# A two-layer gated cross-attention and expert kernel: reordered first steps, resident up weights copied by ScalarE, and products on a zero tile at four places

## The chip, the cores and the metric

The kernel runs on one core of a Trainium2 chip. The core has TensorE (matrix products, results in PSUM), VectorE, ScalarE (activations), GpSimd, and SyncE, which here only issues DMAs. The metric is the device time of one execution in microseconds. Before the change it is 467.69 us, the median of three runs (467.26 to 471.31).

## The reference

Two layers work on `x` (4 batches, 512 tokens, 128 channels) with a context of 77 rows per batch. Each adds a cross-attention of 16 heads of width 8, times tanh of a gate, and then a mixture of 8 experts (128 to 512 to 128 channels, gelu, the best 2 per token), times tanh of a gate:

```python
x = x + tanh(g_xattn[0]) * xattn0(layernorm(x), ctx)
x = x + tanh(g_ffn[0])   * ffn0(layernorm(x))
x = x + tanh(g_xattn[1]) * xattn1(layernorm(x), ctx, positions, mask)
x = x + tanh(g_ffn[1])   * ffn1(layernorm(x))
# ffn: probs = softmax(x @ router); the 2 best experts of each token;
#      out = sum over them of prob * (gelu(x @ w1[e] + b1[e]) @ w2[e] + b2[e])
```

## The kernel before

Every engine has its program written out by hand, in order, with semaphores between them; nothing is scheduled by a tool. What stands in an engine's program is done in that order, and an instruction that waits holds everything behind it on its engine.

**Attention.** The 2048 tokens are done in 8 units of 256 tokens, two to a batch. For a unit TensorE makes scores (`scores`, L963) from which VectorE takes maxima, turns the maxima (`turn_maxima`, L977), makes the scores once more with keys on the partitions (`flipped`, L998 and L1000), which ScalarE exponentiates (L705), multiplies by the values (`values`, L1019) and makes the output and the router's logits (L1085). The keys and queries are in three parts of 32 rows in one tile `qaug` of 128 rows. For batch 0 TensorE makes the three parts itself (`q_first`, L922). For batches 1 to 3 it makes one product (`q_product`, L930), ScalarE and VectorE halve it in `qhi` and `qlo` (L679, L1313), and SyncE spreads it by 12 DMAs per batch (`spread_q`, L403). The rows of batch 0 are normalised by VectorE with seeds from ScalarE; those of batches 1 to 3 of layer 0 by GpSimd (`finish_norm`, L276 to L288), once VectorE has done `guess(b)`. TensorE transposes them (`xn_turn`, L915).

**Dispatch.** GpSimd scatters each token's row twice into a list in device memory sorted by expert (`xd`, L586), which SyncE has cleared by zeros (L425, L427). VectorE makes a table of 39 slots: each is 128 rows of one expert (`soff`).

**Experts.** For each slot s TensorE transposes 128 rows (`x_turn`, L1186), multiplies by the up weights (`up`, L1195), VectorE adds a bias (L1588), ScalarE does the gelu (L848), TensorE multiplies by the down weights (`down`, L1205), VectorE adds a bias (L1603) and GpSimd scatters the result to `yd` (L610). TensorE's order in step s is transpose s+3, up s+2, down s. The down weights of all experts are resident in `W2` (2 MB, one DMA per layer). The up weights with both biases come by one DMA per slot (L452, `arenaA<-in_w1b`, 128 x 644), the rows by another (L459, `arenaA<-xd`). Their places depend on the slot's expert, so SyncE reads offsets into registers, four at a time, for the weights and for the rows separately (L444). There are buffers for 6 slots of weights and 8 of rows.

**Between the layers.** SyncE loads the results (`arenaA<-yd`), ScalarE weights them (`weighted`, L862, L863), VectorE and GpSimd add them to `x`; then attention 1 begins.

## Time and profile before

| | before |
|---|---|
| median of the runs | 467.69 us |
| the profiled execution's own time | 468.7 us |
| its span | 466.9 us |
| busy: TensorE, VectorE, ScalarE, GpSimd | 353.9, 310.5, 193.9, 177.2 us |
| TensorE's mean granted clock | 0.91 of full |
| moved by DMA | 61.5 MB |
| first attention, up to the last scatter's issue | 0 to 135.6 us |
| first row load of the experts, layer 0 and 1 | 140.4 and 359.7 us |
| last transpose of the experts, layer 0 and 1 | 222.1 and 442.4 us |

Time in the profile is counted from the span's start, in microseconds. The stages follow each other with little overlap, so a stage's length is read from the start of one instruction to that of another. A product of four-byte data is shown as two records.

### The profile page before, as it was taken

The numbers are of one execution on the slowest core, as the hardware profiler recorded it, in microseconds if no ns is written. First come the engines' busy times: TensorE is split into PE (matmuls) and PEld (weight loads), VectorE is DVE, ScalarE is ACT, GpSimd is POOL, SyncE is SP. The second block draws the span as 40 slices with busy tenths as digits, with TensorE's granted clock in tenths as the row PEclk, the third lists the DMA queues.
The fourth block names the chain that finished last, engine by engine and source line by source line (L and its number), as shares of the span: only waits on it lengthen the run. The fifth ranks groups of instructions, "written<-read, shape, count | busy, mean of one in ns | idle before, by whom it ended". The sixth has DMA issues, their size and how long they took to land.

```text
span 466.9 us, 10469 instructions
## 1 busy us (share of the span) xinstructions
PE 353.9 (76%) x3114; PEld 291.1 (62%) x3114; DVE 310.5 (67%) x1106; ACT 193.9 (42%) x379; POOL 177.2 (38%) x213
## 2 busy tenths in 40 slices
PE   4596987999607999989507899999930998898930
PEld 3474754667307898879504667777610897888930
DVE  1876676688664668868365867788783566566636
ACT  6545566445322354223264454545441232232314
POOL 6636511334550445635402001344363154444440
PEclk9889999999956999999958999999975899999985
DMA  5503931344145677767192113230114567776717
GB/s 169 101 2 82 159 63 42 92 115 193 41 122 153 184 203 225 221 196 233 45 351 52 46 34 83 64 84 30 32 40 153 138 202 204 214 203 193 232 49 228
DMA packets 60424, 61.54 MB, mean 132 GB/s; under 512 B 19580, under 2 KB 44690, under 8 KB 59954
## 3 DMA queue, kind: packets, MB, share of 16 engines
q1 hardware_dynamic: 55360, 51.95, 41.1%
q0 software_dynamic: 4544, 8.44, 5.1%
q8 instruction: 28, 0.46, 0.4%
q10 hardware_dynamic: 466, 0.49, 0.3%
q14 instruction: 26, 0.21, 0.1%
HBM read 44.97 MB, written 11.71 MB: 121 GB/s over the span
## 4 chain that ended last, share of the span: by engine, by line
PE 40%; SPq 20%; DMA 13%; DVE 8%; issue 8%; ACT 7%; POOL 4%; POOLq 0%; DVEq 0%; ACTq 0%
PE PS L1195 7%; PE PS L1019 7%; DMA arenaA<-in_w1b 6%; SPq L444 6%; PE PS L1205 5%; PE PS L998 4%; POOL xd L586 4%; PE PS L963 3%; SPq L459 3%; PE PS L1000 3%; SPq L403 3%; SPq L452 2%; DMA xd<-XR,dest 2%; DMA arenaA<-yd 2%; PE PS L1085 2%
## 5 line engine op out<-in xcount | busy, mean ns | idle before, releaser
L610 POOL DMA_INDIRECT yd<-arenaB,sidx x78 | 80.2, 1029 | 110.0 <-DVE arenaB L1603 99.6
L586 POOL DMA_INDIRECT xd<-XR,dest x64 | 61.7, 964 | 128.6 <-ACT XR L739 113.3
L848 ACT ACTIVATE arenaB<-arenaB 128x512 f32<-128x512 f32 x78 | 49.0, 630 | 126.1 <-DVE arenaB L1588 123.4
L1195 PE MATMUL PS<-arenaB,arenaA 128*128 128x128 f32 x624 | 87.6, 285 | 12.2 <-DMA arenaA<-in_w1b 10.8
L1195 PEld LDWEIGHTS PS<-arenaB,arenaA 128*128 128x128 f32 x624 | 78.8, 198 | 17.4 <-DVE arenaB L1581 8.8
L1588 DVE TENSOR_TENSOR arenaB<-PS,arenaA 128x512 f32<-128x512 f32 x78 | 53.8, 690 | 48.6 <-PE PS L1195 48.3
L1205 PE MATMUL PS<-W,arenaB 128*128 x624 | 82.3, 275 | 0.1
L1205 PEld LDWEIGHTS PS<-W,arenaB 128*128 128x128 f32 x624 | 75.8, 192 | 0.3 <-issue 0.3
L1322 DVE TENSOR_REDUCE mx<-PS 128x8 f32<-128x616 f32 x64 | 49.3, 794 | 21.0 <-PE PS L963 11.6
L998 PE MATMUL PS<-qaug,kaug 128*103 128x256 f32 x192 | 54.2, 308 | 2.6 <-ACT arenaB L705 1.2
L1000 PE MATMUL PS<-NM,sel 128*103 128x256 f32 x192 | 49.1, 282 | 0.0
L963 PE MATMUL PS<-kaug,qaug 128*128 128x308 f32 x128 | 40.1, 388 | 7.0 <-DVE qaug L1304 5.0
L1186 PE MATMUL PS<-cst,arenaA 128*128 128x128 f32 x78 | 22.3, 288 | 29.4 <-DMA arenaA<-xd 29.4
L705 ACT ACTIVATE arenaB<-PS 103x512 f32<-103x512 f32 x48 | 28.1, 592 | 29.6 <-PE PS L1000 27.2
L705 ACT ACTIVATE arenaA<-PS 103x512 f32<-103x512 f32 x48 | 28.0, 591 | 29.4 <-PE PS L1000 29.2
L998 PEld LDWEIGHTS PS<-qaug,kaug 128*103 128x103 f32 x192 | 32.7, 170 | 6.4 <-ACT arenaB L705 1.8
L1000 PEld LDWEIGHTS PS<-NM,sel 128*103 128x103 f32 x192 | 32.4, 169 | 0.0
L1581 DVE COPY arenaB<-PS 128x128 f32<-128x128 f32 x78 | 22.0, 282 | 14.8 <-PE PS L1186 14.1
L963 PEld LDWEIGHTS PS<-kaug,qaug 128*128 128x128 f32 x128 | 23.8, 204 | 12.6 <-DVE qaug L1304 5.8
L1186 PEld LDWEIGHTS PS<-cst,arenaA 128*128 128x128 f32 x78 | 11.6, 148 | 30.4 <-issue 28.6
L1336 DVE RECIPROCAL arenaB<-PS 128x256 f32<-128x256 f32 x16 | 28.0, 1751 | 3.3 <-PE PS L1019 3.1
L1603 DVE TENSOR_TENSOR arenaB<-PS,arenaA 128x128 f32<-128x128 f32 x78 | 22.6, 290 | 1.7 <-PE PS L1205 1.7
(183 smaller groups left out, 548.9 us busy)
## 6 DMA issues: line engine op xcount, KB each, us to landing
arenaA<-in_w1b SPq DMA_DIRECT2D x78, 322.0 KB, 3.8
arenaA<-xd SPq DMA_DIRECT2D x78, 64.5 KB, 2.9
qaug<-arenaA SPq DMA_DIRECT2D x72, 64.0 KB
W<-in_w SPq DMA_DIRECT2D x2, 2048.0 KB, 10.7
arenaA<-yd SPq DMA_DIRECT2D x16, 256.0 KB, 4.5
yd<-arenaB,sidx POOLq DMA_INDIRECT x78
xd<-zeros SPq DMA_DIRECT2D x2, 516.0 KB, 8.9
X<-in_x SPq DMA_DIRECT2D x4, 256.0 KB, 4.2
```

Of the source, the lines that this page charges most:

```text
L586: pool.indirect_dma_start(xd, bass.IndirectOffsetOnAxis(ap=dest[:, t, k:k + 1], axis=0), XR[:, t, k, :], None).then_inc(sem(f"xd_in{l}"), 16)
L610: pool.indirect_dma_start(yd[l], bass.IndirectOffsetOnAxis(ap=sidx[:, s:s + 1], axis=0), Yb[:, s % 4, :], None, bounds_check=TOPK * B * Q - 1,
L705: act.activation(PTs[(u + l) % 2][:, 2 * k:2 * k + 2, :], bank(4 + (FILLS * u + k) % 2)[0:CH, 0:2 * W2Q].rearrange("p (m q) -> p m q", m=2 ...
L848: act.activation(ge[:, s % 4, :], hb[:, s % 2, :], ACT.Gelu_apprx_tanh)\
L963: last = pe.matmul(bank(g)[:, 0:GK], qaug[:, b % 2, g, at:at + P], kaug[:, l, B * g + b, 0:GK], start=True, stop=(l == 0))
L998: pe.matmul(to, kaug[:, l, B * g + b, CH * c:CH * c + CH], qaug[:, b % 2, g, at:at + W2Q], start=True, stop=False)
L1000: last = pe.matmul(to, sel[:, g, CH * c:CH * c + CH], NM[:, W2Q * u:W2Q * u + W2Q], start=False, stop=True)
L1186: pe.transpose(bank(s % 2)[:, 0:P], XS[:, s % RING, 0:D], ident).then_inc(sem("xT_ps"), 1)
L1195: last = pe.matmul(bank(2 + s % 2)[:, P * n:P * n + P], WS[:, s % WRING, P * n:P * n + P], XT[:, s % 2, :], start=True, stop=True)
L1205: last = pe.matmul(bank(6 + s % 2)[:, 0:D], ge[:, s % 4, P * n:P * n + P], W2[:, bass.ds(at[s] + n * D, D)], start=(n == 0), stop=(n == FC ...
L1322: dve.tensor_reduce(m, s, AX.X, ALU.max).then_inc(sem("max"), 1)
L1588: dve.tensor_tensor(hb[:, s % 2, :].rearrange("p (n q) -> p n q", n=FC), bank(2 + s % 2).rearrange("p (n q) -> p n q", n=FC), WS[:, s % WR ...
```

## The change

It has four parts.

1. **Layout and transfers.** The tile `arenaA` grows: behind 6 row buffers (8 before) and 6 buffers for the biases alone (132 columns instead of 644) come 3 buffers `UP` of 512 columns and `W1`, the up weights of all 8 experts of a layer (2 MB, one DMA per layer, `up_weights`). SyncE issues it when the values of unit 6 (layer 0) or 7 (layer 1) are done. The load per slot, 128 x 132 from `bb`, stays on SyncE, now behind the slot's row load.
2. **Copies.** ScalarE copies the up weights of a slot from `W1` to `UP` (`copy_up`), three slots ahead, behind the gelu. It reads the offsets into registers, four at a time. TensorE's up product waits for the copy.
3. **First steps.** Several steps of the beginning and of the step between the layers stand elsewhere in the programs of all five engines.
4. **Products on a zero tile.** `keep_awake` issues 20 or 16 products of 256 bf16 columns of `zeros`, whose result is not used: at the start, at the start of attention 1 once batch 0 of `x` is done, and ahead of the experts of each layer once all rows are scattered.

```diff
-SW = F + FC + D
+SW = FC + D
+CRING = 3
-RING = 8
+RING = 6
-        arenaA = sb("arenaA", [P, 6144])
+        arenaA = sb("arenaA", [P, RING * ROW + WRING * SW + CRING * F + E * F])
@@ sync
+            def up_weights(l):
+                sp.wait_ge(sem(f"qa_in{l}"), 16 * 3 * G * (B - 1))
+                sp.wait_ge(sem("o_ps"), UNITS * (l + 1) - 1 + l)
+                sp.dma_start(W1, w1[l]).then_inc(sem("w1_in"), 16)
...
                 for s in range(RING, SLOTS):
-                    load_weights(s - RING + WRING)
                     load_rows(s)
+                    load_weights(s)
...
-                for s in range(SLOTS - RING + WRING, SLOTS):
-                    load_weights(s)
@@ gpsimd
-            pool.memset(vbd[:, :, :, :, :], 0.0).then_inc(sem("vbd_zero"), 1)
...
+            pool.memset(qaug[96:128, 0, :, :].bitcast(F32), 0.0).then_inc(sem("rows_zero"), 1)
...
+            finish_norm(TPB, TPB, "xn_pool")
+            apart("xn_pool", 1)
             pool.memset(onesb[:, :], 1.0).then_inc(sem("ones_ready"), 1)
@@ scalar
-            act.wait_ge(sem("zero_ready"), 2)
-            for g in range(G):
-                act.activation(qaug[96:128, 0, g, :], zeros[96:128, 0:1].to_broadcast([32, Q]), ACT.Copy)\
-                   .then_inc(sem("q_zero"), 1)
...
                     xnT_copy(1, 0)
                     first_seed(2, TPB, TPB)
+                    weighted(0, 2)
                     q_high_first(1, 0)
...
+                def copy_up(s):
+                    if s % 4 == 0:
+                        n = min(4, SLOTS - s)
+                        held[0] = nc.values_load_multi_w_load_instructions(
+                            soff[0:1, 0, s:s + n], engines=[mybir.EngineType.Activation], min_val=0,
+                            max_val=(E - 1) * F)[1]
+                    act.activation(UP[:, s % CRING, :], W1[:, bass.ds(held[0][s % 4], F)], ACT.Copy)\
+                       .then_inc(sem("copied"), 1)
...
+                    if s + CRING < SLOTS:
+                        copy_up(s + CRING)
@@ tensor
+            def keep_awake(count, to):
+                blank = zeros[:, 0:D].bitcast(BF16)
+                for _ in range(count):
+                    pe.matmul(to[:, 0:2 * D], blank[:, 0:P], blank, start=True, stop=True)
...
+                    keep_awake(20, bank(7))
...
+                if l:
+                    pe.wait_ge(sem("x_done0"), 1)
+                    keep_awake(16, bank(3))
                 xn_turn(l, 0)
                 if l == 0:
+                    pe.wait_ge(sem("w3_ready"), 2)
+                    k_product(1)
...
+                if l == 0:
+                    xn_turn(0, 1)
                 for u in range(UNITS):
...
-                    if l and u == 0:
-                        q_product(1, 1)
+                    if u == 0:
+                        q_product(l, 1)
...
+                pe.wait_ge(sem(f"xd_in{l}"), 16 * PAIRS)
+                keep_awake(16, bank(5))
...
-                    pe.wait_ge(sem(f"ws_in{s % WRING}"), staged(l, s))
+                    pe.wait_ge(sem("copied"), SLOTS * l + s + 1)
@@ vector
-                    k_low(1)
                     guess(1)
+                    k_low(1)
...
+                if l == 0:
+                    guess(2)
                 for u in range(UNITS):
```

SyncE in the first attention, before: `vbd<-W` is the spreading of v, `qaug<-arenaA` that of q, 12 DMAs to a batch.

```order
L423 DMA box<-boxp 1x8x17 x2
L425 DMA xd<-zeros 128x8x129 [waits zero_ready]
L427 DMA xd<-zeros 1024x1x129
L429 DMA scratch<-in_mask 128x16x77
L430 DMA scratch<-in_posq 32x2048
L387 DMA vbd<-W 77x16x8 [waits vbd_zero,v_ready]
```
```order
L387 DMA vbd<-W 77x16x8
L403 DMA qaug<-arenaA 32x512 [waits t_ps,qhi_ready0]
L403 DMA qaug<-arenaA 32x512 x7
L403 DMA qaug<-arenaA 32x512 [waits qlo_ready0]
L403 DMA qaug<-arenaA 32x512 x3
L495 DMA kaug<-scratch 1x4x77 [waits kconst_ready,kbias_ready]
```

And now, from the second spread of q on:

```order
L406 DMA qaug<-arenaA 32x512 [waits t_ps,qhi_ready0]
L406 DMA qaug<-arenaA 32x512 x7
L406 DMA qaug<-arenaA 32x512 [waits qlo_ready0]
L406 DMA qaug<-arenaA 32x512 x3
L487 DMA xd<-zeros 128x8x129 [waits zero_ready]
L489 DMA xd<-zeros 1024x1x129
L491 DMA scratch<-in_mask 128x16x77
L492 DMA scratch<-in_posq 32x2048
L502 DMA kaug<-scratch 1x4x77 [waits kconst_ready,kbias_ready]
```

The clears, the mask and the positions moved from in front of the second spreading of v and of q to behind both; the third spreading of q is behind all of them in both kernels.

SyncE in the experts, now: two loads of four registers (`TENSOR_LOAD` and the 8 instructions behind it) for four slots, as before (there 128x644 from `in_w1b` stood where 128x132 stands).

```order
L446 TENSOR_LOAD soff
L446 ISA x8
L461 ISA [waits sid_ready,xT_ps]
L461 DMA arenaA<-xd 128x129
L446 TENSOR_LOAD soff
L446 ISA x8
L454 REGISTER_ALU [waits y_ready]
L454 DMA arenaA<-in_bb 128x132
```

ScalarE in the experts, now, where the gelu alone stood before: the copy of 128x512 behind each gelu (L882), and a register load for every fourth.

```order
L882 ACTIVATE arenaB<-arenaB 128x512 [waits h_ready]
L867 TENSOR_LOAD soff
L867 ISA x8
L870 ISA
L870 ACTIVATE arenaA<-arenaA 128x512
```

What moved here is only added: no step of ScalarE left the stage.

## Rows read from the trace of the kernel before

**Rows 1.** The page, part 5: line, engine, operation, count, busy and mean ns, idle before.

```profile
L1195 PE MATMUL PS<-arenaB,arenaA 128*128 128x128 f32 x624 | 87.6, 285 | 12.2 <-DMA arenaA<-in_w1b 10.8
```

**Rows 2.** SyncE in experts 0: timeline and chain (start, us), then waits (us, times, longest).

```profile
161.57 0.33 SPq L459 DMA_DIRECT2D arenaA<-xd  x1
...
169.79 0.33 SPq L459 DMA_DIRECT2D arenaA<-xd  x1
...
163.03 0.87 SPq L444
...
165.10 3.25 DMA arenaA<-in_w1b
...
SPq L452 <- DVE arenaB L1603: 1.7, 3, 1.1
```

**Rows 3.** Timeline of the experts, both layers: SyncE's first row loads, TensorE's transposes.

```profile
140.41 1.89 SPq L459 DMA_DIRECT2D arenaA<-xd  x4
142.50 0.80 PE L1186 MATMUL PS<-cst,arenaA 128*128 128x128 f32 x2 [13.71 <-DMA arenaA<-xd]
...
153.09 0.27 PE L1186 MATMUL PS<-cst,arenaA 128*128 128x128 f32 x1
...
154.99 0.27 PE L1186 MATMUL PS<-cst,arenaA 128*128 128x128 f32 x1
...
222.08 0.27 PE L1186 MATMUL PS<-cst,arenaA 128*128 128x128 f32 x1
...
359.70 1.88 SPq L459 DMA_DIRECT2D arenaA<-xd  x4
...
442.42 0.27 PE L1186 MATMUL PS<-cst,arenaA 128*128 128x128 f32 x1
```

**Rows 4.** Timeline of the first attention, VectorE and TensorE: start, us.

```profile
21.04 1.22 DVE L1304 TENSOR_TENSOR qaug<-PS,qaug 32x1024 fp32r<-32x1024 f32 x1
...
29.39 0.36 PE L998 MATMUL PS<-qaug,kaug 128*103 128x256 f32 x1 [0.47 <-ACT NM L693]
...
43.40 0.66 PE L915 MATMUL PS<-cst,XR 128*128 128x128 f32 x4 [3.04 <-POOL XR L288]
...
44.89 1.98 PE L930 MATMUL PS<-xnT,aw 128*128 128x512 f32 x2
...
69.75 1.10 PE L930 MATMUL PS<-xnT,aw 128*128 128x512 f32 x2
72.88 0.55 PE L963 MATMUL PS<-kaug,qaug 128*128 128x308 f32 x2 [2.03 <-DMA qaug<-arenaA]
...
95.79 0.44 PE L963 MATMUL PS<-kaug,qaug 128*128 128x308 f32 x2
```

**Rows 5.** Timeline of SyncE in the first attention: the three spreads of q.

```profile
35.42 7.57 SPq L403 DMA_DIRECT2D qaug<-arenaA  x12
...
62.54 8.83 SPq L403 DMA_DIRECT2D qaug<-arenaA  x12
...
81.88 7.59 SPq L403 DMA_DIRECT2D qaug<-arenaA  x12
```

**Rows 6.** Chain of both last scatters, and the scatters on the page (median to landing).

```profile
135.55 4.63 DMA xd<-XR,dest
...
354.23 5.31 DMA xd<-XR,dest
...
xd<-XR,dest POOLq DMA_INDIRECT x64, 2.5
```

**Rows 7.** Start of the second attention, timeline; DMA issues between 225 and 262 us.

```profile
245.93 4.58 PE L922 MATMUL PS<-xnT,wq 128*96 128x256 f32 x12 [2.96 <-ACT xnT L661]
...
252.19 0.38 PE L963 MATMUL PS<-kaug,qaug 128*128 128x308 f32 x1 [1.68 <-DVE qaug L1304]
...
qaug<-posd SPq DMA_DIRECT2D x2, 256.0 KB, 11.1
```

**Rows 8.** The page, part 5: the gelu.

```profile
L848 ACT ACTIVATE arenaB<-arenaB 128x512 f32<-128x512 f32 x78 | 49.0, 630 | 126.1 <-DVE arenaB L1588 123.4
```

More of the change, by code:

```diff
@@ L592, in dispatch @@
                     scatter_rows(l, u)
-            for b in range(1, B):
+            for b in range(2, B):
                 finish_norm(TPB * b, TPB, "xn_pool")
@@ L679, in q_high, with key_constants @@
                 act.activation(qhi, bank(7), ACT.Copy).then_inc(sem(f"qhi_ready{l}"), 1)
-            def key_constants(g):
+            def key_constants(g, j0, j1):
                 neg = cst[96:128, C_NEG:C_NEG + H].rearrange("p (g j) -> p g j", g=G)
                 kc = kheads[96:128, 1, :, :, :].rearrange("p (g b) j k -> p g b j k", g=G)
-                for j in range(JH):
+                for j in range(j0, j1):
                     last = act.activation(kc[:, g, :, j, :], neg[:, g, j:j + 1].unsqueeze(2).to_broadcast([32, B, KV]),
                                           ACT.Copy)
-                last.then_inc(sem("kconst_ready"), 1)
+                if j1 == JH:
+                    last.then_inc(sem("kconst_ready"), 1)
             def maxima(l, u):
@@ L754, in router_copies, with weighted @@
                    .then_inc(sem("rwc_ready"), 1)
+            def weighted(l, b):
+                if b == 0:
+                    act.wait_ge(sem("wk_ready"), l + 1)
+                act.wait_ge(sem(f"y_in{l}{b}"), 16 * TOPK)
+                for t in range(TPB * b, TPB * b + TPB):
+                    if l == 0 and b == B - 1:
+                        act.activation(Yin[:, 0, t, :], Yin[:, 0, t, :], ACT.Copy, scale=wk[:, 0, t:t + 1])
+                    last = act.activation(Yin[:, 1, t, :], Yin[:, 1, t, :], ACT.Copy, scale=wk[:, 1, t:t + 1])
+                last.then_inc(sem(f"y_weighted{l}"), 1)
             def attention(l):
@@ L842, in experts @@
             def experts(l):
+                held = {}
+                def copy_up(s):
[6 more added lines that the diff above has]
+                       .then_inc(sem("copied"), 1)
+                act.wait_ge(sem("soff_ready"), l + 1)
+                act.wait_ge(sem("w1_in"), 16 * (l + 1))
+                for s in range(CRING):
+                    copy_up(s)
                 for s in range(SLOTS):
@@ L853, in experts @@
                     act.preload_act_table_set("natural_log_exp_and_others")
-            def weighted(l, b):
-                if b == 0:
-                    act.wait_ge(sem("wk_ready"), l + 1)
-                act.wait_ge(sem(f"y_in{l}{b}"), 16 * TOPK)
-                for t in range(TPB * b, TPB * b + TPB):
-                    if l == 0 and b == B - 1:
-                        act.activation(Yin[:, 0, t, :], Yin[:, 0, t, :], ACT.Copy, scale=wk[:, 0, t:t + 1])
-                    last = act.activation(Yin[:, 1, t, :], Yin[:, 1, t, :], ACT.Copy, scale=wk[:, 1, t:t + 1])
-                last.then_inc(sem(f"y_weighted{l}"), 1)
             for l in range(LAYERS):
@@ L869, in _ @@
                 experts(l)
-                for b in range(B):
+                for b in range(B if l else 2):
                     weighted(l, b)
@@ L1109, in attention @@
                     pe.wait_ge(sem("kl_ready"), 3)
+                if l == 0:
+                    pe.wait_ge(sem("aw_in1"), 32)
+                    v_product(1)
+                    routed_outputs()
                 q_first(l, 1, (0, 1))
@@ L1441, in attention @@
                     last.then_inc(sem("kaug_ready"), 1)
+                    guess(1)
                     k_low(1)
-                    guess(1)
                 q_low_first(l, 0)
@@ L1460, in attention @@
                     if u == 0:
+                        q_low(l, 1)
                         if l == 0:
[L1462 to L1463 removed]
+                            guess(3)
                         else:
@@ L1479, in attention @@
                         if l == 0:
-                            guess(3)
+                            split_bias()
                     if u:
@@ L1687 @@
         "router": np.stack([a["L0_ffn_w_router"], T(a["L1_ffn_gate_w"])], 1),
-        "w1b": w1b,
+        "w1": np.stack([u.reshape(P, E * F) for u in ups]),
+        "bb": bb,
         "w2": w2,
```

113 lines of the change are left out of this document (52 added, 61 removed).

## The prediction

> **What bounds the kernel now.** I read the page first, then the waits of TensorE and of SyncE, then the timeline stage by stage. On the page the stall that one sees in the expert stages is a wait of TensorE for the up weights [rows 1]: 10.8 us in both stages, put down to the transfer. What a reader should ask is when those transfers were issued. The timeline of SyncE between two row loads four slots apart shows eight DMA issues and two register loads in 8.22 us, with no idle stretch; one load of four registers takes 0.87 us, and from its start at 163.03 to the next issue at 165.10 it is 2.07; twice that, and the eight issues take the other 4.1 us, 0.51 each. Over the whole first expert stage the queue waited 1.7 us for a buffer [rows 2]. TensorE, when nothing is late, needs 1.90 us a slot, 7.58 for four [rows 3]. So SyncE's queue sets the pace in the expert stages (2.06 us a slot at best), and the size of the transfers adds to it.
>
> The first attention has other limits: 3.0 us in which TensorE waits for rows that GpSimd normalises, the stretch behind it at TensorE's lower level (a product that takes 1.10 us at 69.75 takes 1.98 at 44.89), and 2.0 us at 72.88 for the queue that spreads q [rows 4]. That queue runs without a break from the first spread to the third [rows 5]. Between attention and experts the last scatter takes 4.63 and 5.31 us to land where the usual one takes 2.5 [rows 6]. At the start of the second attention TensorE waits for a copy that ScalarE makes late, then works at the lower level [rows 7].
>
> **The first steps (layer 0 up to the first flipped product).** The four zeroings leave ScalarE, so the seeds and the rows come about 2 us earlier. That is not 2 us for the kernel: the second k product now stands behind the transposes, ScalarE's second k copy and its two head copies stand before its first q copy, so by the order of its steps that copy stays where it is and ends near 19.2. VectorE's part of q began at 21.04 because `guess(1)` was in front of it [rows 4]; it can begin at 19.3: 1.75 us. The v product and `routed_outputs` go into TensorE's wait for q, 0.6 us off the path at the end, and score products at the higher level give 0.5. The 20 warming products run while TensorE waits for the constants; cover: 4 us of waiting. Sum 2.8 us, first flipped product at 26.6 for 29.39. Ends: 0 (GpSimd's `sel` copy now stands behind 7 us of `finish_norm`, which would make it 25.5 by my order of its steps, 1 us of slack) and 4.
>
> **The rest of the first attention.** `guess(2)` comes before the units, so GpSimd has the rows of batch 2 some 7 us after 28.6, before they are wanted at about 37: the 3.0 us stall and the slow stretch behind it (1.7) go. The second spread of q is moved ahead of the clearing of `xd`, the mask and the positions, and behind `spread_v(1)` only: the 2.0 us at 72.88 go. What is late next is the third spread. Everything that was moved is still in front of it: from the first spread's start to the third's end the queue worked for 54.05 us [rows 5] and will do so again. The first spread starts earlier, since q of batch 1 is now made after the first two flipped products: 2.8 us behind the first flipped product instead of 6.0, so at 29.4. The third then ends at 83.5, and 1.5 us later (as between the end of the second spread, 71.37, and the product at 72.88) the score product of unit 6 can start: 85.0 for 95.79. TensorE alone would be there at 81.3 (26.6 and the old distance of 66.4, less 11.7 for the stalls, the slow stretch, ScalarE's late exponents and the transposes that move ahead). I take the queue's 85.0, a gain of **10.8 us** with the first steps in it. Ends: 6 (the first q copy or the queue later than I place them) and 14.5 (TensorE's own time).
>
> **Attention to experts.** Behind the last scatter four weight loads of 322 KB were under way; now four of 66 KB are, and the 2 MB of up weights are issued when the last unit but one (layer 0) or the last (layer 1) has its values, over 15 us ahead, and end ahead of it. The scatter should take about its usual 2.5 us. In layer 1 all of that counts, 2.6 us; in layer 0 SyncE's own register load ends near 139.2, so 1.2 us count. Sum **3.8**; ends 0 (nothing of it) and 5.0 (both in full).
>
> **Experts.** The transfer per slot shrinks from 322 to 66 KB, but SyncE still issues two DMAs a slot and two register loads every four. I start at the first row load, 140.41 and 359.70 [rows 3]. Four rows, load, two biases, load, two rows, then slots 6 and 7 and a load: row 8 is issued 12.2 us later. Seven rounds of 8.22 bring row 36 to 69.7 us, row 38 to 73.8, and with the 2 us from issue to transpose at 142.50, transpose 38 to 75.8. It was 82.7 in layer 1 (442.42 less 359.70, where I count 6.4 of the difference of 6.9, since a few issues may still be held up), and 81.7 in layer 0, which also has the position transfer and its wait in the queue, about 1.1 and some waits behind the mask steps: I count 4.4 of 4.8. Everything behind transpose 38 is TensorE's own and stays. Sum **10.8**; ends 0 (no gain) and 18 (TensorE's pace). ScalarE gets a copy of 128x512 each slot. Its price is that of the gelu, which has the same shape and reads and writes the same memory: 0.63 [rows 8]; with a quarter of a register load, 0.52 (2.07 by four), its work is 1.78 us a slot, under 2.06. A gelu that waits behind a load and a copy (2.7 us) is some 1.4 us beyond its turn; the product that wants it comes 2.2 us after it at the earliest. So I price the copy at nothing; its cover is 0.3 us a slot.
>
> **The warming products** are 16 or 20 products of 256 two-byte columns. At the lower level two records of 512 four-byte columns take 1.98 us [rows 4], so one of these takes a quarter of one record, 0.25 at most, and 16 take 4 us. Ahead of the experts that is the 2.1 us in which rows are on their way and up to 1.9 more, and the first slots give about as much back, as they then run at the higher level. TensorE is ahead of SyncE until slot 9 in any case, so both are priced at nothing; if the cover goes (rival B), they still cancel. The Trainium skill, page "TensorE: Matmul & The Clock Gate", section "HAM oscillation — how this bites in real kernels", puts the penalty of a throttled stretch at half its length. By it the slow 4 us at the start of each expert stage would give back 2 us each and the time would be 4 us lower than my sum; the trace speaks against it here, since the queue of SyncE holds TensorE back from slot 9 on.
>
> **Start of the second attention.** Two weightings that stood between the transposes and ScalarE's copy are moved behind it, and TensorE is warm: copy at 243.0 for 245.2, q products in about 2 us for 3.7, scores possible at 248.7. But the positions' transfer was issued at 238.5 behind 2 MB of down weights and takes 11.1 us [rows 7], so they start at 249.8 for 252.19: **2.4 us**. Ends 0.5 (the weighting moved behind `maxima` now delays GpSimd's part of x and VectorE) and 3.5.
>
> **Sum**: 10.8 + 3.8 + 10.8 + 2.4 = 27.8 us. The profiled execution took 468.7 us (span 466.9), 1.0 above the median of 467.7: 440.9 by its own time, 439.9 by the median. I forecast **440 us**, 5.9% less.
>
> **The rivals.**
> *A. ScalarE becomes the pace of the experts.* It works 1.78 us a slot by my count; with 0.4 us more (register steps not seen on it before, the three position steps) it is at 2.15, the pace of before, and the 10.8 us are gone: 451. Speaks for it: in-order engine, gelu, copy and load in one queue. Against: the 2.2 us of slack.
> *B. The transfer was the bound, not the queue.* The page's row says so [rows 1]. Then TensorE runs at 1.90 a slot and transpose 38 comes 72.7 us behind the first row load, 3.1 to 4.2 sooner in each layer: 433. The Trainium skill, page "DMA: Bandwidth & Descriptors", section "Measured (HBM→SBUF, 128 partitions, SWDGE, issued from GpSimd)", asks for transfers of 1 MiB or more, which is what the one load of 2 MB does. Against it stands the round of 8.22 us without idle time [rows 2].
> *C. The first attention gives most back.* The third spread, or the copies of ScalarE around it, are later than I place them: gain 4 instead of 10.8, 447.
> *D. Slower than before.* ScalarE's step per slot decides everything from about 2.4 us: the copy is wanted by the up product, the gelu behind it by the down product, and TensorE waits for both. At 2.6 us a slot the experts last 78 times 0.54 us longer than I forecast, 42 us: 482. It needs a copy of 1.5 us, of which no row shows a sign.
> *E. The reorder does nothing* (another wait of the same size in its place) and the experts gain half: 458.
>
> **Chances**: forecast 0.46 (own range 434 to 446), A 0.14, B 0.12, C 0.16, D 0.05, E 0.07. Range for 8 in 10: 431 to 453, which takes in the forecast, B, C and A. What a measurement can tell from no change is about 1%: faster by more than that (under 463) 0.93, within 0.02, slower 0.05.
>
> **What would show it.** In the new profile: no wait for GpSimd's rows before unit 1; the second spread of q before the clears, and TensorE waiting for the third at about 83; scatter landing in 2.5 to 3 us; SyncE still issuing without a break in rounds of 8.2 us, TensorE's transposes 2.06 us apart on average and waits for `xd` rows where waits for weights were; ScalarE busy near 60% in the experts; no wait of the up product for the copy. The forecast is wrong if rounds of SyncE show idle time (B), if the gelu ends what TensorE waits for (A, D), or if score products of unit 6 start after 88 (C).

## The result

The changed kernel takes **458.7 us** (median of 4 runs, 454.5 to 461.6), the kernel before 469.5 beside it (467.3 to 472.1): ratio **0.973**, 95% interval 0.967 to 0.979. The ratio leaves out executions that took over 1.5% more than the fastest of their kernel; the medians hold all four. Forecast were 440 us, range 431 to 453. The direction was right, the size was not: the profiled execution took 457.0 us (span 455.2), 11.7 less than before where 27.8 were forecast.

Stage by stage, from the two traces (us; the third column is what the prediction gave the stage):

| stage | before | after | gain | forecast |
|---|---|---|---|---|
| start to the score product of unit 6 | 95.79 | 87.14 | 8.65 | 10.8 |
| from there to the first row load of the experts | 44.62 | 43.67 | 0.95 | 1.2 |
| first row load to transpose 38, layer 0 | 81.67 | 83.47 | **-1.80** | 4.4 |
| transpose 38 to the first score product of layer 1 | 30.11 | 27.34 | 2.77 | 2.4 |
| from there to the first row load, layer 1 | 107.51 | 107.52 | **-0.01** | 2.6 |
| first row load to transpose 38, layer 1 | 82.72 | 81.65 | 1.07 | 6.4 |
| the rest | 24.48 | 24.41 | 0.07 | 0 |
| sum | 466.9 | 455.2 | 11.7 | 27.8 |

Of the 16.1 us that are missing, 11.5 are in the two expert stages, 2.6 in the second attention, 2.2 in the first. The page after, part 5 (line, engine, operation, count, busy and mean ns, idle before); L1228 is the up product that was L1195 in [rows 1], L1219 the transpose, L870 ScalarE's copy, L882 the gelu of [rows 8], L908 the products on the zero tile:

```profile
L1228 PE MATMUL PS<-arenaB,arenaA 128*128 128x128 f32 x624 | 83.3, 277 | 2.3 <-DVE arenaB L1614 2.3
...
L882 ACT ACTIVATE arenaB<-arenaB 128x512 f32<-128x512 f32 x78 | 49.0, 628 | 68.5 <-DVE arenaB L1621 64.9
...
L870 ACT ACTIVATE arenaA<-arenaA 128x512 f32 x78 | 47.9, 619 | 13.2 <-issue 13.1
...
L908 PE MATMUL PS<-zeros 128*128 128x256 bf16 x68 | 14.8, 410 | 30.2 <-DMA xd<-XR,dest 19.4
...
L1219 PE MATMUL PS<-cst,arenaA 128*128 128x128 f32 x78 | 22.4, 289 | 12.7 <-DMA arenaA<-xd 12.7
```

The 10.8 us of waiting for the up weights [rows 1] are gone, and waits of 12.7 us for rows stand in their place (5.9 in layer 0, 6.8 in layer 1, all inside the stages). The copy costs ScalarE 0.62 us, as priced from the gelu. Where the rows were held up is seen in the timeline of SyncE, layer 0 (start, us; L461 rows, L454 biases), against the round of 8.22 in [rows 2]:

```profile
130.81 1.89 SPq L461 DMA_DIRECT2D arenaA<-xd  x4
134.81 0.84 SPq L454 DMA_DIRECT2D arenaA<-in_bb  x2
137.76 2.17 SPq L461 DMA_DIRECT2D arenaA<-xd  x3
140.11 0.33 SPq L454 DMA_DIRECT2D arenaA<-in_bb  x1
140.68 0.33 SPq L461 DMA_DIRECT2D arenaA<-xd  x1
142.77 0.33 SPq L454 DMA_DIRECT2D arenaA<-in_bb  x1
145.66 0.34 SPq L461 DMA_DIRECT2D arenaA<-xd  x1
...
184.69 0.33 SPq L461 DMA_DIRECT2D arenaA<-xd  x1
187.52 0.33 SPq L454 DMA_DIRECT2D arenaA<-in_bb  x1
190.04 0.33 SPq L461 DMA_DIRECT2D arenaA<-xd  x1
```

and in its waits for that stage (line, waited for, us, times, longest):

```profile
SPq L454 <- DVE arenaB L1636: 4.6, 3, 2.4
```

Row 8 is issued at 145.66, 14.9 us after the first row load; the prediction said 12.2. From row 8 to row 36 the queue took 61.8 us in layer 0 and 60.9 in layer 1; seven rounds of 8.22 are 57.5. Beside its register loads the queue now stands at bias loads that wait for a sum of VectorE (L1636): 142.77 is 2.1 us behind the row before it, 187.52 is 2.8 behind, where 0.51 is usual. TensorE shows the other side of it: its first and last transposes are at 132.61 and 214.28 (142.50 and 222.08 in [rows 3]), with this between:

```profile
132.61 0.33 PE L1219 MATMUL PS<-cst,arenaA 128*128 128x128 f32 x1
...
140.14 0.33 PE L1219 MATMUL PS<-cst,arenaA 128*128 128x128 f32 x1 [2.55 <-DMA arenaA<-xd]
...
214.28 0.27 PE L1219 MATMUL PS<-cst,arenaA 128*128 128x128 f32 x1
```

The other places, timeline (start, us), which answer to [rows 4], [rows 5] and [rows 7]: first steps, third spread, start of the second attention, start of the experts of layer 1.

```profile
19.85 1.02 ACT L678 ACTIVATE qaug<-PS 96x1024 fp32r<-96x1024 f32 x1
20.90 1.22 DVE L1337 TENSOR_TENSOR qaug<-PS,qaug 32x1024 fp32r<-32x1024 f32 x1 [1.26 <-ACT qaug L678]
26.14 1.35 DVE L1362 CAST HL<-mx 128x32 fp32r<-128x32 f32 x1
26.24 1.21 POOL L591 CAST sel<-arenaB 128x1236 fp32r<-128x1236 f32 x1
27.77 0.62 PE L1004 MATMUL PS<-cst,HL 128*32 128x128 f32 x4 [2.51 <-DVE HL L1363]
29.07 0.34 PE L1025 MATMUL PS<-qaug,kaug 128*103 128x256 f32 x1
...
77.05 8.63 SPq L406 DMA_DIRECT2D qaug<-arenaA  x12
87.14 0.55 PE L990 MATMUL PS<-kaug,qaug 128*128 128x308 f32 x2 [0.50 <-DMA qaug<-arenaA]
...
241.62 0.60 PE L990 MATMUL PS<-kaug,qaug 128*128 128x308 f32 x1 [3.32 <-DMA qaug<-posd]
...
349.12 3.57 PE L908 MATMUL PS<-zeros 128*128 128x256 bf16 x16 [10.43 <-DMA xd<-XR,dest]
352.48 0.64 PE L1219 MATMUL PS<-cst,arenaA 128*128 128x128 f32 x2
```

The first flipped product comes at 29.07, hardly earlier than 29.39 and not at 26.6. That it is earlier at all is not shown: in ten profiled kernels with exactly these first steps it comes at 29.03 to 30.66, in the three with the old ones at 28.86 to 29.39. From it to unit 6 the forecast holds to 0.3 us (58.1 for 58.4), limited by the third spread. The last scatter of layer 1, in the chain of waits, takes 2.43 us for the 5.31 of [rows 6]:

```profile
346.55 2.43 DMA xd<-XR,dest
```

### The profile page after: what moved, and what is told of

The parts are those of the page before. It is cut to its first block, busy times and chain, and to the rows that moved or that the text cites. A ratio compares the mean times of both kernels' runs of the same rounds, so it can differ in the third digit from the quotient of the medians.

```text
span 455.2 us, 10943 instructions
## 1 busy us (share of the span) xinstructions
PE 360.6 (79%) x3182; PEld 295.8 (65%) x3182; DVE 313.1 (69%) x1106; ACT 233.7 (51%) x453; POOL 180.0 (40%) x214
## 4 chain that ended last, share of the span: by engine, by line
PE 39%; SPq 25%; DMA 12%; DVE 8%; issue 7%; ACT 5%; POOL 2%; POOLq 0%; DVEq 0%
SPq L446 7%; PE PS L1228 7%; PE PS L1238 7%; PE PS L1046 6%; DMA arenaA<-xd 5%; SPq L406 5%; PE PS L1025 4%; PE PS L1027 3%; PE PS L990 3%; SPq L454 3%; SPq L461 3%; DMA qaug<-posd 3%; SPq L502 2%; PE PS L993 2%; PE PS L1112 2%
## 5 line engine op out<-in xcount | busy, mean ns | idle before, releaser
L1228 PE MATMUL PS<-arenaB,arenaA 128*128 128x128 f32 x624 | 83.3, 277 | 2.3 <-DVE arenaB L1614 2.3
L882 ACT ACTIVATE arenaB<-arenaB 128x512 f32<-128x512 f32 x78 | 49.0, 628 | 68.5 <-DVE arenaB L1621 64.9
L1228 PEld LDWEIGHTS PS<-arenaB,arenaA 128*128 128x128 f32 x624 | 76.0, 192 | 3.6 <-DVE arenaB L1614 3.4
L870 ACT ACTIVATE arenaA<-arenaA 128x512 f32 x78 | 47.9, 619 | 13.2 <-issue 13.1
L908 PE MATMUL PS<-zeros 128*128 128x256 bf16 x68 | 14.8, 410 | 30.2 <-DMA xd<-XR,dest 19.4
L1219 PE MATMUL PS<-cst,arenaA 128*128 128x128 f32 x78 | 22.4, 289 | 12.7 <-DMA arenaA<-xd 12.7
L908 PEld LDWEIGHTS PS<-zeros 128*128 128x128 bf16 x68 | 9.4, 143 | 34.2 <-issue 19.5
## 6 DMA issues: line engine op xcount, KB each, us to landing
W<-in_w SPq DMA_DIRECT2D x2, 2048.0 KB, 11.7
```

What stands on the lines that cost most here:

```text
L870: act.activation(UP[:, s % CRING, :], W1[:, bass.ds(held[0][s % 4], F)], ACT.Copy)\
L882: act.activation(ge[:, s % 4, :], hb[:, s % 2, :], ACT.Gelu_apprx_tanh)\
L1228: last = pe.matmul(bank(2 + s % 2)[:, P * n:P * n + P], UP[:, s % CRING, P * n:P * n + P], XT[:, s % 2, :], start=True, stop=True)
```

## The experiments

Two things were open: what held the expert stages, and what ate the first steps. All times are medians of 4 runs beside runs of the kernel before (468.7 to 471.6 in the four groups, so the ratios are what compares; the changed kernel's is 0.973 from its own group, it was not run again in these). "First row load to transpose 38" below is called the distance; it was 83.5 and 81.7 us in the changed kernel.

### 1. Biases two slots behind the rows

```
-                for s in range(4, WRING):
-                    load_weights(s)
                 for s in range(4, RING):
                     load_rows(s)
                 for s in range(RING, SLOTS):
                     load_rows(s)
-                    load_weights(s)
+                    load_weights(s - 2)
```

(and the last two behind the loop.)

> The changed kernel with one order changed in SyncE's queue: the load of biases is issued two slots behind the load of rows (after row s comes bias s-2, not bias s), so that what it waits for (the sum of slot s-8, not s-6) is long done. Theory 1 (SyncE and the slots hold each other): row s+1 stands behind a bias load that waits for the sum of slot s-6, and this is why row 8 came 14.9 and 14.0 us behind the first row load, not 12.2, and why the seven rounds behind it took 61.8 and 60.9 us, not 57.5. Then row 8 comes at 11.3 us (8 rows and 2 bias loads at 0.51, 3 register loads at 2.07), the rounds are 8.2 each, and transpose 38 comes about 75 us behind the first row load where it came 83.5 and 81.7: some 450 us or less in all. Rival (the slots themselves are late, or rows land late, and the queue only shows it): the holds stay, and the time moves by less than 3 us, 456 or more.

450.4 us, ratio 0.963 (0.955 to 0.972). In layer 1 the distance is 75.8, the number forecast for the change itself, though by other terms: row 8 comes at 11.2 us (14.0 in the changed kernel; two bias loads fewer stand ahead of it), the seven rounds take 58.8 (60.9). The only wait left in the queue's list there is 0.5 us for the scatter. In layer 0 it is 81.8, not 75: TensorE's waits (line, waited for, us, times, longest) are now VectorE's copies of the rows:

```profile
PE PS L1228 <- DVE arenaB L1614: 4.7, 3, 2.8
PE PS L1219 <- DMA arenaA<-xd: 2.8, 4, 1.1
```

So theory 1 holds for layer 1 and for a part of layer 0: there row 8 comes at the forecast 12.2, but the rounds behind it take 63.3 us.

### 2. Register loads of SyncE without the range check

```
-  engines=[mybir.EngineType.SP], min_val=0, max_val=top)[1]
+  engines=[mybir.EngineType.SP], skip_runtime_bounds_check_because="...")[1]
```

> The changed kernel with SyncE's register loads shortened: no range check and no steps for it behind each load of four registers (four pairs of about 0.17 us in the trace). Theory 2 (SyncE's queue is the pace of the expert stages): from the start of a register load to the next issue 1.3 to 1.6 us instead of 2.07, rounds of four slots of 6.7 to 7.3 us possible where 8.2 was the least, under TensorE's own 7.58; TensorE sets the pace, transpose 38 comes 75 to 76 us behind the first one in both layers (81.7 and 78.3 now), 449 to 451 us in all. Rival (the time that rows take to land, or VectorE's and ScalarE's steps, set it): less than 3 us, 456 or more.

443.9 us, ratio 0.948 (0.939 to 0.957): more than the 449 to 451 expected. The load itself still takes 0.88 us, but from the issue before it to the one behind it pass 1.48 us where 2.51 did (8.22 less twice 1.03 makes rounds of 6.2 us possible). The distances are 77.5 and 73.7, from the first transpose 74.2 and 70.3. TensorE sets the pace; a slot takes 1.85 us in layer 1.

### 3. The same in the kernel before

> The kernel before the change with SyncE's register loads shortened in the same way (no range check, nothing else). Tells apart what paced the experts before: if the queue of SyncE (theory 2), TensorE's waits for the up weights shrink and transpose 38 comes 3 to 6 us nearer to the first one per layer, 457 to 463 us in all. Rival (the 322 KB per slot were the pace, as the row of the page says): the transfers still take their time and the kernel stays within 3 us of 468.

455.5 us, ratio 0.969 (0.962 to 0.977): this one cut in the old kernel is worth as much as the whole change. The distances are 77.0 and 72.7, with 322 KB a slot and no copy on ScalarE, against 77.5 and 73.7 with 66 KB and the copy. With the queue relieved, the smaller transfers and the copy are together worth nothing; neither was tried alone. That the size counted before because the queue left no lead, so that the landing was part of the wait, is my reading and not tested. Of TensorE's waits in the first 60 us of the first expert stage this is left behind the first rows, and none is for weights:

```profile
PE PS L1196 <- DVE arenaB L1582: 2.2, 2, 1.1
```

### 4. The order alone, in the kernel before

```
+                for s in range(WRING, RING):
+                    load_weights(s)
                 for s in range(RING, SLOTS):
-                    load_weights(s - RING + WRING)
                     load_rows(s)
+                    load_weights(s)
```

> The kernel before with nothing but the order of SyncE's expert loads taken from the change: the load of row s stands behind the weight load of slot s-1, which waits for the sum of slot s-7, where it stood behind that of slot s-2, which waits for the sum of slot s-8. (Ring sizes, transfer sizes and everything else as before.) Theory 1 (the order couples queue and slots more tightly): transpose 38 comes 2 to 5 us further from the first row load in each layer than 81.7 and 82.7, 472 to 478 us in all. Rival (the order does not matter, the ring of six rows or ScalarE's copy did it): within 1.5 us of 469 us.

476.8 us, ratio 1.018 (1.010 to 1.026). The distance in layer 0 grows by 5.1 us to 86.8, in layer 1 by 0.2 to 82.9; another 3.2 us of the profiled difference arises ahead of the experts, where the edit changes nothing (see the first attention, below). What changes in both layers is the kind of wait. TensorE before, layer 1, and with the order of the change:

```profile
PE PS L1186 <- DMA arenaA<-xd: 15.7, 3, 14.7
PE PS L1195 <- DMA arenaA<-in_w1b: 6.1, 8, 1.7
```

```profile
PE PS L1186 <- DMA arenaA<-xd: 22.4, 8, 15.0
```

6.1 us of waiting for weights and 1.0 for rows (15.7 less the 14.7 of the stage's start) become 7.4 for rows (22.4 less 15.0). That is the picture of the changed kernel, made by the order alone. In the queue's own list the waits for a sum grow from 1.7 to 6.4 us in layer 0 and from 0.2 to 3.4 in layer 1. The 2 to 5 us expected per layer came in one of the two.

### 5. Without the products on the zero tile ahead of the experts

> The changed kernel without the 16 products on the zero tile ahead of the experts in both layers; TensorE still waits for the last scatter there. My account: in layer 1 they ran 3.2 us from the landing of the scatter and ended 1.4 us after the first rows were there, in layer 0 they ended when the rows came; without them the first four slots run at the lower level and cost about the same. Time within 1.5 us of the changed kernel's. Rival 1 (they are worth it: half of some 8 us at the lower level comes back twice): 3 to 8 us slower than with them. Rival 2 (they delay the first bias load's release and through it the ring): 1.5 to 3 us faster.

461.2 us, ratio 0.986 (0.977 to 0.995). In layer 1 the first transpose now comes 1.9 us after the first row load (3.3 with them), the first three slots run at the lower level (an up product of 1.9 to 2.1 us for 1.06), and the distance is 81.1 for 81.7; in layer 0 it is 84.9 for 83.5. Inside the stages that is nearly the even trade expected, 0.9 us for the products. In all it is slower than the changed kernel by 2.4 us in the medians, and by 1.3%, some 6 us, in the ratios: more than my 1.5, and inside the 3 to 8 of rival 1. The intervals just touch (0.977 to 0.979), and 2.7 of the 4.3 us between the two profiled spans arose between transpose 38 of layer 0 and the first row load of layer 1, most of it in the second attention. So the traces give the products about 1 us; what they are worth in all stays open.

### 6. The second attention

Three edits, each alone: the weightings of batch 3 into ScalarE's idle time; positions ahead of the down weights; 24 more products in TensorE's wait.

```
+                if l:
+                    keep_awake(24, bank(3))
                 pe.wait_ge(sem(f"qlo_ready{l}"), 1)
                 scores(l, 0, 0)
```

> The changed kernel with ScalarE's eight weightings of batch 3 (0.29 us each) taken from behind the copy of the maxima, where the first exponent of the second attention waits for them, into ScalarE's wait ahead of its second q copy (5.3 us idle there). Theory 3: the first exponent comes 8.5 us or less behind the first score product instead of 9.8, all later steps of the second attention 1.3 to 2.4 us earlier, 456.5 to 457.5 us in all. Rival: GpSimd's part of x or a transfer is the limit there and nothing moves.

> The changed kernel with SyncE's issue of the 2 MB of down weights of layer 1 moved behind the first two transfers of positions. Theory 4 (second attention): the positions landed 11.6 us after their issue because they queued behind the 2 MB; TensorE waited 3.3 us for them (4.0 in another run), its granted clock fell to the lower level in the wait, and the score products ran at that level for 2 to 5 us. With the positions first they land in 3 to 5 us, the score products wait for VectorE's part of q alone, start 26.2 us behind transpose 38 (27.3 now), run at the higher level, and the first flipped product comes 6.2 us behind the first score product (7.5 now): 2.4 us less than the changed kernel in the profiled run, 455 to 457 in the median. Rival: the positions land as late as before, since they are 2 transfers of 256 KB through 32 rows each; nothing moves.

> The changed kernel with 24 more products on the zero tile in the second attention, between the first q products and the first score product, where TensorE waits 3.3 us or more for positions. Theory 4b (clock): in the runs so far the granted clock fell to the lower level in that wait and the score products ran at it for 2 to 6 us, the first flipped product coming 7.5 to 9.0 us behind the first score product; the run in which it did not fall had 6.2. With products in the wait the clock stays at the higher level there in every run: 6.2 us, and 1.3 to 2.8 us less in all, 456 to 457.5 median. Rival: the products themselves delay the scores (24 at 0.11 to 0.2 us, 2.6 to 4.8 us) or the clock falls all the same: 458.7 or more.

The medians are 459.9 (0.974), 459.8 (0.977) and 457.1 (0.977): none differs measurably from the changed kernel. In the traces each shows a part. With the weightings moved, the first value product comes 4.05 us behind the first flipped one for 4.57: 0.5 us, not 1.3 to 2.4. With the positions first (profiled in an execution of 464.6 us), the score product no longer waits for them but 2.7 us for VectorE's part of q: a wait took the place of the one removed. The products in the wait do what they should. Here are two stretches of the changed kernel (span of the stretch, busy of PE, PEld, DVE, ACT, POOL; then the granted clock), and the same of the run with 24 products:

```profile
242.00:244.00 2.00, 2.00 (x9) 1.46 (x9) 0.80 (x1) 0.00 (x0) 0.00 (x0) 0.50 0.00 0
244.00:246.00 2.00, 2.00 (x12) 1.32 (x10) 1.26 (x2) 0.03 (x1) 0.00 (x0) 0.82 0.00 0
```

```profile
242.00:244.00 2.00, 2.00 (x13) 1.32 (x12) 1.36 (x2) 0.00 (x0) 0.00 (x0) 1.00 0.04 8
244.00:246.00 2.00, 1.80 (x13) 1.22 (x11) 1.54 (x3) 1.18 (x2) 0.00 (x0) 1.00 0.00 0
```

From the first score product to the first flipped one pass 6.21 us with the products, and 6.7 and 6.6 in the two later kernels that have them too. Without them it is 7.54 in the changed kernel and 7.5 to 9.0 in nine others, behind waits of 2.3 to 4.5 us; only in that of experiment 1 it is 6.22, behind a wait of 3.29. So a wait of the same length (3.3 us) was followed by the lower level in most executions and not in one, and the loss is 0 to 2.8 us. That may be a part of why runs of one kernel spread over 7 us here.

### 7. The first steps

The second k product back ahead of the transposes; GpSimd's selector copy moved ahead of its norm; and the k product with the v product back behind the scores.

> The changed kernel with the second k product of TensorE put back ahead of the transposes, where TensorE waits 2.6 us for VectorE's rows. Theory 5a (first steps): ScalarE could copy that product only at 15.8 (14.0 before the change), so its first q copy came 1.8 us later and ate what the missing zeroings gave; with the product back it is copied by 13 and the first q copy ends near 19, the first score products come at 20.7 for 22.5. First flipped product 0.5 to 1.8 us earlier than 29.07. Rival: the transposes of batch 0 are then late by the product's own 2 to 3.7 us and the q copy stays at 20.9 or later: 0 or slower.

> The changed kernel with GpSimd's copy of the selectors (128x1236, 1.21 us) moved ahead of its part of the norm of batch 1. Theory 5b: VectorE's cast of the maxima took 1.35 us at 26.14, where the same cast took 0.18 in the kernel before and takes 0.18 in layer 1, because GpSimd's copy of the selectors ran at the same time (26.24 to 27.45); apart from each other the cast takes 0.2 us and the first flipped product comes 1.2 us earlier than in the changed kernel, 27.9 for 29.07. Rival 1: the cast is late for another reason (its operands) and still takes over 1 us. Rival 2: any work of GpSimd slows it, its norm of batch 1 too, which will now run at that moment: the cast is still over 1 us.

> The changed kernel with the second k product ahead of the transposes, and with the second v product and the routed outputs back behind the first scores, as before the change (on TensorE and ScalarE). In the run with the k product alone put back, the first q copy of ScalarE began at 15.7 for 19.85, but TensorE then waited 4.1 us ahead of the v product, its clock fell, and the scores came at 23.85. By theory 5a the scores now wait for VectorE's part of q alone, which ends near 20.9: first score product at 21.0 to 21.7 (22.5 in the changed kernel), first flipped product at 27.3 to 28.3 (29.07), the whole first attention that much earlier, since the queue that spreads q starts from it. 457 to 458 us. Rival: something else that is late next (the maxima's cast beside GpSimd's copy, the lower level after TensorE's wait) takes it back: first flipped product at 29 or later.

459.5 (0.980), 462.2 (0.986), 462.9 us (0.986): none is faster, and none brings the first flipped product forward as expected: 30.07, 30.93 and 29.59 for 29.07. The mechanisms can be read nevertheless. With the k product back, ScalarE's first q copy starts at 15.71 for 19.85, which is what theory 5a says; but TensorE then stands 4.1 us, comes back at the lower level, and the first scores are at 23.85. With the v product behind them as well they are at 21.15, as expected, but at the lower level; the cast is long again and the first flipped product is at 29.59. With the selector copy moved the cast takes 0.18 us, as expected; but TensorE is at the lower level from 18 to 26 us (0.50 granted), the first scores come at 24.73, and the first flipped product at 30.93 where 27.9 was expected. So what the cast's delay costs the kernel is not shown by taking it away.

The rows show what delays the cast. With the selector copy moved (VectorE's row, then GpSimd's):

```profile
17.85 1.06 DVE L1295 TENSOR_SCALAR misc<-misc 128x4 f32<-128x4 f32 x1
...
17.65 1.24 POOL L582 CAST sel<-arenaB 128x1236 fp32r<-128x1236 f32 x1
...
29.17 0.18 DVE L1362 CAST HL<-mx 128x32 fp32r<-128x32 f32 x1
```

and in the last of the three kernels:

```profile
26.31 1.17 DVE L1361 CAST HL<-mx 128x32 fp32r<-128x32 f32 x1
```

The cast takes 0.18 us alone. Beside the copy it takes 1.35 (26.14 to 27.49; the copy ends at 27.45) or 1.17 (to 27.48), and when the copy is moved, another tiny VectorE instruction takes 1.06 for 0.17 and ends with it (18.91, the copy at 18.89). The kernel before had the same meeting at another place, ahead of VectorE's part of q (both end near 20.5):

```profile
19.27 1.26 DVE L1260 TENSOR_SCALAR misc<-misc 128x4 f32<-128x4 f32 x1
...
19.29 1.21 POOL L569 CAST sel<-arenaB 128x1236 fp32r<-128x1236 f32 x1
```

The Trainium skill, page "SBUF — State Buffer", section "🔬 SBUF: two separate sides", calls the port pair that GpSimd shares with some of VectorE's instructions an exclusive lock: the one that starts first holds it for its whole instruction and the other blocks. By that rule the delay is what is left of GpSimd's work, and the ends agree in all four cases. The starts do not show the order in two of them: the VectorE instruction begins 0.02 and 0.10 us ahead of the copy in the kernel before and in the changed one, each time while a shorter GpSimd copy was running (from 19.14 and 26.09, 0.23 us each); only in the other two (17.85 and 26.31) has the long copy plainly begun.

### 8. VectorE's position steps, and the combinations

The first two combine the cuts of 1 and 2; the second adds the three edits of 6; the third adds the last of 7 to the second. The fourth is the first with the position steps cut to 64 of 2048 columns, so it leaves the low parts of most positions out.

> The changed kernel with both cuts in SyncE's part: bias loads issued two slots behind the rows, and register loads without the range check. Each alone gave 8 and 15 us, by theory out of the same waits: the queue alone with TensorE's own pace as the floor. Then both together give hardly more than the second: transpose 38 comes 70.3 us behind the first one in layer 1 (no less, TensorE's pace), 72 to 74 in layer 0 (some waits for VectorE's mask steps stay), 441 to 444 us in all. Rival (they are separate costs): 436 or less.

> The last kernel, with the positions ahead of the down weights of layer 1, the weightings of batch 3 moved into ScalarE's wait, and 24 products in the wait ahead of the second attention's scores. Expected: what each has in the second attention adds up (the first score product 0.5 to 1 us nearer to transpose 38, the first flipped product 6.2 us behind it, 0.5 us for the weightings): 2 to 4 us under the kernel of the same call with the two cuts alone, 438 to 441. Rival: the warming products push the scores back, no difference.

> All of it together: the last combined kernel (two cuts in SyncE's part, positions first, weightings moved, products in the wait) with the first steps as in the kernel beside it. 1 to 2 us under 441 us if the first steps gain in their own run, 441 otherwise.

> The changed kernel with the two cuts in SyncE's part (443 us), in which VectorE's two steps that make the positions in the first expert stage (2.3 us each over 2048 columns) cover 64 columns only; so the positions' low parts are left out of the result. Theory 6: what still separates the first expert stage (73.6 us from the first transpose to the last) from the second (69.2) is these two steps, behind which VectorE's copy of the next rows waits: 69.5 to 71 us in the first stage, 3 to 4 us less in all, 439 to 441 us. Rival: ScalarE's three position steps (1.9 us each) or the mask steps hold it: over 72.5 us, within 1.5 us in all.

443.4 (0.943), **441.0** (0.942, 0.935 to 0.950), 444.1 (0.942) and 441.6 us (0.939). The third was expected below the second and is not. The two cuts do not add up: they take the same waits away. The distances are 76.9 and 72.2. With the position steps cut, TensorE's waits in the first expert stage come down to this,

```profile
PE PS L1229 <- DVE arenaB L1615: 0.2, 1, 0.2
```

where 2.3 us in 3 waits stood, and from the first transpose to the last pass 70.1 us for 73.6 (69.7 in layer 1): theory 6 holds for the stage, and the two stages are then alike; in the whole time it shows as 1.7 us in the medians, inside the noise. The second combination beats the changed kernel by 3% and the one before by 6%, nearly all of it by the cuts in SyncE's part.

## Why the prediction was off

**What bounds the kernel: right.** SyncE's queue paced both expert stages, and rival B (the transfer was the bound, 433 us) is refuted by experiment 3. But the conclusion drawn from it was not carried through: a queue that is the bound is not relieved by smaller transfers. The change takes no issue per slot and no register load off it.

**Experts, 10.8 us, came to -0.7: the step that failed.** It is "seven rounds of 8.22", with "a few issues may still be held up". The rounds averaged 8.8 and 8.7 us. Against the forecast's terms, row 8 came 2.7 us (layer 0) and 1.8 us (layer 1) late, the seven rounds took 4.3 and 3.4 longer, the two rows behind them 0.4 and 0.5 less, and from the issue of row 38 to its transpose passed 3.2 and 3.1 for 2.0.

Two things went wrong there. The first is a reading of the kernel before. Rows 8 and 36 of its two layers are issued at

```profile
152.60 0.34 SPq L459 DMA_DIRECT2D arenaA<-xd  x1
...
213.86 0.33 SPq L459 DMA_DIRECT2D arenaA<-xd  x1
...
371.25 0.33 SPq L459 DMA_DIRECT2D arenaA<-xd  x1
...
433.39 0.33 SPq L459 DMA_DIRECT2D arenaA<-xd  x1
```

that is 61.3 and 62.1 us apart: rounds of 8.8 and 8.9 on average, as long as after the change. The 8.22 of [rows 2] is the second shortest of those fourteen rounds, though the queue's list has only 1.7 and 0.2 us of waits for sums (some single issues are shown at 0.6 to 1.8 us for 0.33; why stays open). The prediction took one short round as the pace and counted the difference as gain.

The second is the order. The prediction listed the new order of the loads and timed it without its waits. The bias load of slot s waits for the sum of slot s-6, and row s+1 now stands behind that load, so row s waits behind the sum of slot s-7, where in the kernel before it stood behind that of slot s-8: one slot of lead less. The first hold shows it at once: row 4 comes late behind five other steps, the down product of slot 1 stands behind transpose 4 on TensorE, its sum is late, and with it bias 7, the register load behind it, and row 8, which the kernel before had at 12.2 and 11.6 us. So the change lost 2.7 and 2.5 us up to row 8, kept the rounds as they were (0.5 longer, 1.2 shorter), and won 1.4 and 2.2 between the issue of row 38 and its transpose. Experiment 1 puts row s behind the sum of slot s-9 and gets 75.8 us in layer 1 by this edit alone; experiment 4 puts the hold into the old kernel, in layer 0 with its full price, in layer 1 with hardly any, and why layer 1 was spared there stays open. In layer 0 VectorE's two position steps of 2.3 us take 3.5 us on top, as measured with the queue relieved (experiment 8); the prediction had allowed 1.1 for the position transfer and "some waits" for the masks, and had not priced these steps.

**The first steps, 2.8 us, came to 0.3.** "By the order of its steps that copy stays where it is and ends near 19.2" failed: it ended at 20.87, since the k product behind the transposes reaches ScalarE 1.8 us later. Then the cast took 1.17 us longer than alone, because GpSimd's copy had been moved onto it; the prediction looked at that copy for its own lateness alone, not for what it does to VectorE. It also put VectorE's late part of q in the kernel before down to `guess(1)` standing in front of it; 1.1 us of that was this same copy (experiment 7). The change moved the meeting and did not remove it. **The rest of the first attention** was right: the waits for GpSimd's rows and the second spread are gone, the third spread ends at 85.7 and holds unit 6 by 0.5 us, 2.1 us later than the 85.0 forecast, which is what the first steps lack.

**The gain there is larger than one execution shows.** Of three profiled kernels with the old first attention, two had TensorE at the lower level from 73 to 83 us, right behind the 2.0 us wait at 72.88 of [rows 4]; the profiled one had not. From the first flipped to the last value product that makes 96.7 and 97.0 us for 93.0. In the fourteen profiled kernels with the new one it is 83.7 to 87.0.

**Attention to experts, 3.8, came to 0.95 in layer 0 and 2.9 for the scatter in layer 1**, as forecast; but the products on the zero tile, which wait for that scatter, end 3.5 us after it, 1.4 after the rows are there. The prediction priced this at nothing; inside the stages that is right to 0.9 us (experiment 5). **The second attention** gave 2.77 for 2.4 up to its first scores, limited by the positions as said, and lost 2.4 from there to its last value product, which the prediction did not have: 1.3 by the lower level that followed the new wait of 3.3 us, 0.5 by the weightings, the rest of 0.6 was not taken apart. Another 0.5 is lost between that product and the last scatter, so the scatter's gain of 2.9 is used up: -0.01 in the table.

**Rivals.** A and D (ScalarE the pace) did not come: with the queue relieved TensorE ran at 1.85 us a slot beside the copy. C did not come by its own sign (scores of unit 6 after 88; they started at 87.14). E is what happened in size (458 forecast for it), but by luck: the reorder kept 8.65 and the experts nothing, and the forecast of 440 without the 10.8 of the reorder and half of the 10.8 of the experts would have made 456. It had 0.07. The copy's price held (0.62 for 0.63), and TensorE waited for a gelu once, 0.6 us.

## What to carry to other kernels

When a queue is the bound, count what an edit takes off the queue; a smaller transfer behind the same issue takes nothing. Read every wait in the new order of a queue as a link of a ring: what it waits for, how many slots back, and what now stands behind it. And look at the cheap part of a queue's work: the range check behind a register load cost more here than the load (1.03 against 0.88 us), and taking it off in the kernel before was worth as much as the whole change. And take the pace of a queue from a whole stage, not from one round: the best round of a kernel is not what it does on average.

## What the hardware showed

- A load of four registers takes 0.88 us on SyncE (0.87 in [rows 2]) and 0.31 on ScalarE; four checks add 1.03 us on SyncE.
- A VectorE instruction of 0.17 us (a cast, a scalar step) beside a copy of GpSimd took until that copy's end, 1.06 to 1.35 us in four kernels. Not every VectorE instruction is delayed: beside GpSimd's memset of 15.80 to 17.60 us in the changed kernel the two BATCH_NORM groups took 0.86 and 0.38 us, as with GpSimd idle at 29.08 and 29.98, while the scalar step behind them took 0.72 for 0.17 and ended at 17.63.
- A wait of TensorE of 2 to 4 us can be followed by 2 to 10 us at the lower level (0.50 granted) or by none; the same code shows both in different executions. A gain that is read from one execution carries that uncertainty, here up to 4.0 us at one place.
